# An embedding, attention and FFN tower on one core: n turned by VectorE blocks and a scratch tensor instead of DMA transposes

## The chip, the core and the metric

The kernel runs on one core of a Trainium2 chip. The core has four engines that compute, each with its own list of instructions: TensorE (PE, matmuls), VectorE (DVE), ScalarE (ACT) and GpSimd (POOL). SyncE (SP) only issues DMAs. The engines meet at semaphores. The metric is the device time of one execution in microseconds (us).

## What is computed

32 sequences of 512 tokens are embedded, and a tower is built from each; then one attention layer and one ternary FFN layer follow, each behind a layernorm and with a residual.

```python
x = emb_table[sequences] * sqrt(128) + positional_encoding       # (B, 512, 128)
x = transpose(x, (0, 2, 1))                                      # (B, 128, 512)
xc = conv1d(pad(x), conv_w) + conv_b                             # 3 taps
h = concatenate([softpos(x, spos0), softpos(xc, spos1)], axis=1) # (B, 512, 512)
# softpos(x, s): [x ; einsum('bjt,jk->bkt', softmax(x, axis=1), s)]
n = layernorm(h)
q, k, v = split(n @ w_qkv.T + b_qkv)
h = h + softmax(q @ k.T / sqrt(512)) @ v @ w_out.T + b_out
h = h + layernorm(h) @ ternary(w_ffn).T + b_ffn
```

## The kernel before

**Precision and tiles.** Everything is f32 to the eye, but a TensorE product is made from f16 halves: each operand is a high half (the value rounded to f16) and a low half (what is left), and a product is three f16 matmuls (hi x hi, hi x lo, lo x hi, lines 549 to 551). A sequence is a 512 x 512 matrix of 4 tiles of 128 rows. ScalarE makes high halves (`*_half`), and VectorE or GpSimd the low ones (`*_rest`): GpSimd for n (line 451), n2 (465), the probabilities p (458) and the channel softmax `sel` (444), VectorE for x, q and v.

**Turning.** Scores and attention need n, p and n2 also turned (row and column exchanged). `n`, `p`, `n2` and `sel` are turned by DMA transposes of the f16 halves, tile by tile, all issued by SyncE (lines 282 to 318). x goes another way: VectorE transposes 32 x 32 blocks (`turn_x`, line 1077), SyncE writes the result to a tensor in HBM (`spill_x`) and reads it back with the blocks in their places (`move_x`, four DMAs of 32 partitions each).

**The schedule.** Each engine runs a hand-written list per step; step b works on four sequences at once: attention of b, queries and values of f = b + 1, the tower and first layernorm of g = b + 2, the embedding of e = b + 3, and the FFN of b - 1. Steps 1 to 26 are a loop of pairs; the others are written out. Two sets of tiles alternate (p = 0, 1).

TensorE, in a step: convolution(g), scores(b) 0 and 1, extension(g, 0) and the transpose of the convolution, scores 2 and 3, ffn(b - 1) 0 to 3, queries(f) 0 to 2, extension(g, 1), queries 3, attend(b) 0 to 3, values(f) 0 to 3. extension(g, 1) waits for `sel_t_hi` and `sel_t_lo` of the convolution's channels.

SyncE, in a step: turn_p 0 to 3 (eight transposes), spill_x(e), turn_sel(g, 1), two stores of y, move_x(e), two more stores, turn_sel(e, 0), turn_n(g) 0 to 2, turn_n2(b, 0), turn_n(g, 3), turn_n2(b) 1 to 3. A DMA stands behind the waits of all before it.

GpSimd, in a step: add_ffn_bias(b - 1) x4 (line 482), p_rest 0 to 2 (458), sel_rest(g, 1) (444), p_rest 3, sel_rest(e, 0), the gather of the embedding rows of e + 1 (435), add_attention_bias(f) x4 (475), n_rest(g) 0 to 2 (451), n2_rest 0 (465), n_rest 3, n2_rest 1 to 3.

ScalarE takes, in the same order of work, store_conv (852), score_exp (920) and prob_half (927) for each tile, sel_half (839), query_half (909), ln1_normalise(g) x4 (885), n_half(g) (892), then ln2_guess (863, 865), ln2_normalise (898) and n2_half (905) tile by tile, store_x (845, 848) and value_half (914).

VectorE: embed (1070), ln1_stats (1117), score_shift (1167 to 1172), channel_shift and channel_softmax (1089 to 1107), add_ffn (1211), query_row_term x4 (1147, one number per row of n, which the softmax of the scores needs in the next step), query_rest (1153), ln1_scale (1130 to 1139), then for each tile add_attention (1182), ln2_stats (1189 to 1192) and ln2_scale (1199 to 1205), with x_rest (1113) ahead of add_attention 3, and value_rest (1159).

Of the kernel before, what the change touches and what calls it, by code (L numbers as in the profile page):

```python
# [13 lines left out]
P = 128  # L14
# [32 lines left out]
def lm_tower(nc, ids, emb, pos, conv_w, conv_b, spos0, spos1, w_qkv, b_qkv, w_out_t, b_out, w_ffn_t, b_ffn, out):  # L47
# [6 lines left out]
    with ctx:  # L54
# [94 lines left out]

        x_dram = nc.dram_tensor("x_turn", [P, NT, P], F32, kind="Internal").ap()  # L150
# [52 lines left out]
        n_ready, n_high, n_split = sem("n_ready"), sem("n_high"), sem("n_split")  # L203
        nt_landed = sem("nt_landed")
# [41 lines left out]
        def _(sp):  # L246
# [98 lines left out]
            def step(b, p, S=True, G=True, TW=True, FR=True):  # L345
# [68 lines left out]
        def _(pool):  # L414
# [76 lines left out]
            def step(b, p, S=True, G=True, QV=True, TW=True, FR=True, more=True):  # L491
# [960 lines left out]
```

## Time and profile before

| | |
|---|---|
| median of three runs | 1734.48 us (1733.85 to 1736.85) |
| the profiled execution | 1735.09 us, its span 1732.8 us |
| TensorE busy | 1714.7 us, 99% of the span, 7922 matmuls |
| VectorE busy | 1231.8 us, 71% |
| ScalarE busy | 911.6 us, 53% |
| GpSimd busy | 978.6 us, 56% |
| mean granted clock of TensorE | 0.997 |

The page gives the busy time of each engine in one execution. Averages hide who waits for whom, so the questions to put to the trace are: what does a repeated step look like (the busy times of a stretch), what does TensorE wait for (the waits), and how do the instructions of one step follow each other on the engines that feed it (the timelines). In a timeline a row gives start and duration; instructions on one engine overlap a little, so the next can start up to 0.1 us before the last ends.

### The profile page before, as it was taken

To read this page: it belongs to the slowest core of one execution; us is meant where nothing else is said; L and a number is where in the kernel's file an instruction comes from. 1 tells how busy PE (TensorE), PEld (TensorE's weight loads), DVE (VectorE), ACT (ScalarE), POOL (GpSimd) and SP (SyncE) were. 2 spreads that over 40 slices of the span, in tenths; PEclk is the share of its full clock that TensorE was granted. 3 is DMA by queue.
4 is the path that set the end of the run, shared out by engine and by line. 5 is a ranking of instruction groups with operands and counts; after the bars stand their busy time and mean duration, and the time that the engine had idled before them with its cause. 6 is when DMAs were issued, how large, how long until landed. Compare 5 with 4: busy or idle time off the path is not lost.

```text
span 1732.8 us, 28690 instructions
## 1 busy us (share of the span) xinstructions
PE 1714.7 (99%) x7922; PEld 786.9 (45%) x7922; DVE 1231.8 (71%) x2944; ACT 911.6 (53%) x1771; POOL 978.6 (56%) x869
## 2 busy tenths in 40 slices
PE   8989999999999999999999999999999999999999
PEld 4534444444444444444444444444444444444444
DVE  5777776777777677776777777777766777776655
ACT  4454565555455554564545555554564545555533
POOL 3355565565656565565565656565555565655444
PEclk9999999999999999999999999999999999999999
DMA  5244444444435444444444434444444445445334
GB/s 186 58 80 107 98 101 106 115 103 115 108 83 115 106 112 112 94 102 107 113 105 115 105 83 117 106 109 115 85 107 110 110 103 121 95 94 110 89 76 110
DMA packets 530900, 181.32 MB, mean 105 GB/s; under 512 B 489136, under 2 KB 505520, under 8 KB 530864
## 3 DMA queue, kind: packets, MB, share of 16 engines
q1 hardware_dynamic: 526768, 172.50, 43.0%
q0 software_dynamic: 4096, 8.40, 2.2%
q8 instruction: 16, 0.26, 0.1%
q14 instruction: 20, 0.16, 0.0%
HBM read 22.94 MB, written 41.68 MB: 37 GB/s over the span
## 4 chain that ended last, share of the span: by engine, by line
PE 88%; DVE 4%; ACT 3%; issue 2%; SPq 1%; DMA 1%; POOL 0%; ACTq 0%; DVEq 0%; POOLq 0%
PE mm L549 23%; PE mm L550 23%; PE mm L551 23%; PE mm L623 6%; PE mm L622 6%; PE fr L559 1%; PE fr L560 1%; PE fr L561 1%; PE mm L630 1%; PE mm L638 1%; PE fr L576 1%; DMA sel_t_lo<-sel_n_lo 1%; PE fr L585 1%; PE fr L578 1%; PE fr L577 1%
## 5 line engine op out<-in xcount | busy, mean ns | idle before, releaser
L465 POOL TENSOR_TENSOR n_lo<-w_sb,n_hi 128x512 f16<-128x512 f32 x128 | 148.2, 1158 | 232.7 <-ACT n_hi L905 232.5
L458 POOL TENSOR_TENSOR w_sb<-w_sb 128x512 f16<-128x512 f32 x128 | 151.7, 1186 | 198.2 <-ACT w_sb L927 198.2
L909 ACT ACTIVATE q_hi<-mm,q_bias 128x512 f16<-128x512 f32 x128 | 87.7, 687 | 244.0 <-PE mm L551 244.0
L549 PE MATMUL mm<-vo_hi,nt_hi 128*128 128x512 f16 x512 | 194.1, 379 | 1.6 <-DVE q_lo L1153 1.6
L549 PE MATMUL mm<-nt_hi,m_hi 128*128 128x512 f16 x512 | 194.9, 381 | 0.0
L550 PE MATMUL mm<-nt_lo,m_hi 128*128 128x512 f16 x512 | 194.9, 381 | 0.0
L551 PE MATMUL mm<-nt_hi,m_lo 128*128 128x512 f16 x512 | 194.6, 380 | 0.0
L920 ACT ACTIVATE w_sb<-mm,s_bias 128x512 f32<-128x512 f32 x128 | 88.0, 687 | 202.6 <-DVE s_bias L1172 202.6
L551 PE MATMUL mm<-v_hi,pt_lo 128*128 128x512 f16 x512 | 194.1, 379 | 0.0
L550 PE MATMUL mm<-v_lo,pt_hi 128*128 128x512 f16 x512 | 194.1, 379 | 0.0
L551 PE MATMUL mm<-nt_hi,q_lo 128*128 128x512 f16 x512 | 194.1, 379 | 0.0
L549 PE MATMUL mm<-v_hi,pt_hi 128*128 128x512 f16 x512 | 194.1, 379 | 0.0
L551 PE MATMUL mm<-vo_hi,nt_lo 128*128 128x512 f16 x512 | 194.1, 379 | 0.0
L549 PE MATMUL mm<-nt_hi,q_hi 128*128 128x512 f16 x512 | 194.1, 379 | 0.0
L550 PE MATMUL mm<-nt_lo,q_hi 128*128 128x512 f16 x512 | 194.1, 379 | 0.0
L550 PE MATMUL mm<-vo_lo,nt_hi 128*128 128x512 f16 x512 | 194.1, 379 | 0.0
L623 PE MATMUL mm<-tern,n2t_lo 128*128 128x512 f16 x496 | 188.0, 379 | 0.0
L622 PE MATMUL mm<-tern,n2t_hi 128*128 128x512 f16 x496 | 188.0, 379 | 0.0
L451 POOL TENSOR_TENSOR n_lo<-n,n_hi 128x512 f16<-128x512 f32 x124 | 141.4, 1162 | 65.8 <-ACT n_hi L892 65.8
L435 POOL DMA_INDIRECT gathered_sb<-in_emb,idx x128 | 135.1, 1056 | 59.1 <-issue 33.1
L1159 DVE TENSOR_TENSOR v_lo<-mm,v_hi 128x512 f16<-128x512 f32 x128 | 82.7, 686 | 115.7 <-ACT v_hi L914 115.7
L1153 DVE SCALAR_TENSOR_TENSOR q_lo<-mm,q_bias,q_hi 128x512 f16<-128x512 f32 x128 | 95.1, 748 | 82.0 <-ACT q_hi L909 80.2
(146 smaller groups left out, 3389.7 us busy)
## 6 DMA issues: line engine op xcount, KB each, us to landing
out_h<-res SPq DMA_DIRECT2D x64, 256.0 KB, 2.7
out_h<-w_sb SPq DMA_DIRECT2D x64, 256.0 KB, 2.6
x_turn<-x_blk SPq DMA_DIRECT2D x31, 256.0 KB, 2.2
x_t<-x_turn SPq DMA_DIRECT2D x124, 64.0 KB, 2.7
w_sb<-in_w_qkv SPq DMA_DIRECT2D x8, 256.0 KB, 4.5
gathered_sb<-in_emb,idx POOLq DMA_INDIRECT x128
pt_hi<-w_sb SPq DMA_TRANSPOSE x128, 2.4
pt_lo<-w_sb SPq DMA_TRANSPOSE x128, 2.4
```

The source lines that it names most:

```text
L435: nc.gpsimd.indirect_dma_start(out=gathered_sb[:, c, :], out_offset=None, in_=emb, in_offset=bass.IndirectOffsetOnAxis(ap=idx[:, c:c + 1], ...
L451: nc.gpsimd.tensor_tensor(out=n_lo[:, j, :], in0=n[:, j, :], in1=n_hi[:, j, :], op=ALU.subtract).then_inc(n_split, 1)
L458: nc.gpsimd.tensor_tensor(out=p_lo[:, j, :], in0=prob[:, j, :], in1=p_hi[:, j, :], op=ALU.subtract).then_inc(p_split, 1)
L465: nc.gpsimd.tensor_tensor(out=n2_lo[:, j, :], in0=n2[:, j, :], in1=n2_hi[:, j, :], op=ALU.subtract).then_inc(n2_split, 1)
L549: nc.tensor.matmul(dst[:, :], a_hi(c), b_hi(c), start=(c == 0), stop=False)
L550: nc.tensor.matmul(dst[:, :], a_hi(c), b_lo(c), start=False, stop=False)
L551: last = nc.tensor.matmul(dst[:, :], a_lo(c), b_hi(c), start=False, stop=(c == NT - 1))
L622: nc.tensor.matmul(dst[:, :], t_hi[:, c, half(j)], tern[:, c, :], start=(c == 0), stop=False)
L623: last = nc.tensor.matmul(dst[:, :], t_lo[:, c, half(j)], tern[:, c, :], start=False, stop=(c == NT - 1))
L909: nc.scalar.activation(q_hi[:, j, :], mm[QUERY_BANK[j]][:, :], ACT.Identity, bias=q_bias[:, j:j + 1]).then_inc(q_high, 1)
L920: nc.scalar.activation(prob[:, j, :], mm[SCORE_BANK[j]][:, :], ACT.Exp, bias=s_bias[:, j:j + 1], scale=SCALE, accum_out=p_sum[:, j:j + 1]) ...
L1153: nc.vector.scalar_tensor_tensor(out=q_lo[:, j, :], in0=mm[QUERY_BANK[j]][:, :], scalar=q_bias[:, j:j + 1], in1=q_hi[:, j, :], op0=ALU.add ...
```

## The change

n is turned the way x is. The tiles `n_hi` and `n_lo`, the eight DMA transposes per sequence and their semaphore go. In their place:

- VectorE transposes the blocks of the f32 tile n into `n_blk` (`turn_n`, four instructions, two behind ln2_stats 0 and two behind ln2_stats 1).
- SyncE writes `n_blk` to the HBM tensor `n_turn` (`spill_n`, 1 MB) and reads it back over n (`move_n`, four DMAs), the latter once the row terms have read n.
- ScalarE and GpSimd form the halves from the turned n, writing `nt_hi` and `nt_lo` directly (`nt_half`, `nt_rest`), at the end of the step's list; before, they formed the halves ahead of the turning.
- The row terms are formed in the step that normalises n, behind ln2_stats 2, and have two sets of tiles.
- Queries wait for `nt_split`, the low halves, instead of the transposes' landing.

```diff
-            def turn_n(g, p, j):
-                if j == 0 and not early(g, 2):
-                    sp.wait_ge(scores_ready, 4 * g - 4)
-                    settle()
-                sp.wait_ge(n_high, 4 * g + (j - 3))
+            def spill_n(g):
+                sp.wait_ge(n_turned, 4 * g)
                 settle()
-                sp.dma_start_transpose(nt_hi[p][:, :, half(j)], n_hi[:, j, :]).then_inc(nt_landed, 16)
-                sp.wait_ge(n_split, 4 * g + (j - 3))
+                sp.dma_start(n_dram[:, :, :], n_blk[:, :, :]).then_inc(n_spilled, 16)
+
+            def move_n(g):
+
+                sp.wait_ge(row_term_ready, 4 * g + 4)
                 settle()
-                sp.dma_start_transpose(nt_lo[p][:, :, half(j)], n_lo[:, j, :]).then_inc(nt_landed, 16)
+                sp.wait_ge(n_spilled, 16 * g)
+                settle()
+                for m in range(NT):
+                    sp.dma_start(n[m * BLK:(m + 1) * BLK, :, :],
+                                 n_dram[:, m, :].rearrange("(i p) t -> p i t", i=NT)).then_inc(n_moved, 16)
...
-            def n_rest(g, j):
-                pool.wait_ge(n_high, 4 * g + (j - 3))
-                if j == 0 and not early(g, 2):
-                    pool.wait_ge(nt_landed, 128 * g - 128)
-                nc.gpsimd.tensor_tensor(out=n_lo[:, j, :], in0=n[:, j, :], in1=n_hi[:, j, :],
-                                        op=ALU.subtract).then_inc(n_split, 1)
+            def nt_rest(g, p, c):
+                pool.wait_ge(nt_high, 4 * g + (c - 3))
+                nc.gpsimd.tensor_tensor(out=rows(nt_lo[p][:, c, :]), in0=turned_n(c), in1=rows(nt_hi[p][:, c, :]),
+                                        op=ALU.subtract).then_inc(nt_split, 1)
...
-            def n_half(g, j):
-                act.wait_ge(n_ready, 4 * g + (j + 1))
-                if j == 0 and not early(g, 2):
-                    act.wait_ge(nt_landed, 128 * g - 128)
-                nc.scalar.activation(n_hi[:, j, :], n[:, j, :], ACT.Copy).then_inc(n_high, 1)
+            def nt_half(g, p, c):
+                if c == 0:
+                    act.wait_ge(n_moved, 64 * g)
+                    if not early(g, 2):
+                        act.wait_ge(scores_ready, 4 * g - 4)
+                nc.scalar.activation(rows(nt_hi[p][:, c, :]), turned_n(c), ACT.Copy).then_inc(nt_high, 1)
...
+                if early(b, 1):
+                    for c in range(NT):
+                        nt_half(f, 1 - p, c)
...
+            def turn_n(g, j):
+                dve.wait_ge(n_ready, 4 * g + (j + 1))
+                if j == 0 and not early(g, 2):
+                    dve.wait_ge(n_spilled, 16 * g - 16)
+                nc.vector.transpose(
+                    n_blk[:, :, :].rearrange("p m (c j b) -> p j c m b", c=NT, j=NT)[:, j].bitcast(U32),
+                    n[:, j, :].rearrange("p (c m a) -> p c m a", c=NT, m=NT).bitcast(U32)).then_inc(n_turned, 1)
```

What this does to the lists. On GpSimd, from the attention bias of one step (`attn_bias`) to the last low half of p of the next (`w_sb<-w_sb`); `n_lo<-n,n_hi` is n_rest, `n_lo<-w_sb,n_hi` is n2_rest, `nt_lo` the new nt_rest. Before:

```order
L475 TENSOR_TENSOR res<-h,attn_bias 128x512 x4
L451 TENSOR_TENSOR n_lo<-n,n_hi 128x512 x3
L465 TENSOR_TENSOR n_lo<-w_sb,n_hi 128x512
L451 TENSOR_TENSOR n_lo<-n,n_hi 128x512
L465 TENSOR_TENSOR n_lo<-w_sb,n_hi 128x512 x3
L482 TENSOR_TENSOR w_sb<-w_sb,b_ffn_sb 128x512 x4
L458 TENSOR_TENSOR w_sb<-w_sb 128x512 x3
```

The same stretch of GpSimd's list after the change:

```order
L482 TENSOR_TENSOR res<-h,attn_bias 128x512 x4
L472 TENSOR_TENSOR n_lo<-w_sb,n_hi 128x512 x4
L458 TENSOR_TENSOR nt_lo<-n,nt_hi 128x512 x4
L489 TENSOR_TENSOR w_sb<-w_sb,b_ffn_sb 128x512 x4
L465 TENSOR_TENSOR w_sb<-w_sb 128x512 x3
```

The four subtractions on n moved from ahead of those on n2 to behind them, directly ahead of the FFN bias and the low halves of p.

On SyncE, from turn_sel(e, 0) on to the first transpose of p of the next step. Before, the list ran:

```order
L293 DMA_TRANSPOSE nt_hi<-n_hi 128x4x128
L296 DMA_TRANSPOSE nt_lo<-n_lo 128x4x128
L315 DMA_TRANSPOSE n2t_hi<-n_hi 128x4x128
L318 DMA_TRANSPOSE n2t_lo<-n_lo 128x4x128
L293 DMA_TRANSPOSE nt_hi<-n_hi 128x4x128
L296 DMA_TRANSPOSE nt_lo<-n_lo 128x4x128
L315 DMA_TRANSPOSE n2t_hi<-n_hi 128x4x128
L318 DMA_TRANSPOSE n2t_lo<-n_lo 128x4x128
```

After the change the same place reads:

```order
L289 DMA_TRANSPOSE sel_t_hi<-sel_n_hi 128x4x128
L292 DMA_TRANSPOSE sel_t_lo<-sel_n_lo 128x4x128
L297 DMA n_turn<-n_blk 128x2048
L326 DMA_TRANSPOSE n2t_hi<-n_hi 128x4x128
L329 DMA_TRANSPOSE n2t_lo<-n_lo 128x4x128
L326 DMA_TRANSPOSE n2t_hi<-n_hi 128x4x128
L329 DMA_TRANSPOSE n2t_lo<-n_lo 128x4x128
L306 DMA n<-n_turn 32x4x512 x4
L326 DMA_TRANSPOSE n2t_hi<-n_hi 128x4x128
L329 DMA_TRANSPOSE n2t_lo<-n_lo 128x4x128
```

The transposes of n are gone; one spill stands ahead of those of n2, and the four moves stand between tile 1 and tile 2 of n2.

On VectorE, at the second tile of the attention output; before:

```order
L1189 BN_STATS stats<-res 128x6
L1191 MEMSET spare 128x1
L1192 BN_AGGR mv<-stats 128x2
L1182 SCALAR_TENSOR_TENSOR res<-mm,p_rcp,res 128x512
L1199 TENSOR_SCALAR rstd<-mv,rstd 128x1
```

and after:

```order
L1196 BN_STATS stats<-res 128x6
L1198 MEMSET spare 128x1
L1199 BN_AGGR mv<-stats 128x2
L1146 STREAM_TRANSPOSE n_blk<-n 128x4x4x32 x2
L1189 SCALAR_TENSOR_TENSOR res<-mm,p_rcp,res 128x512
L1206 TENSOR_SCALAR rstd<-mv,rstd 128x1
```

Two block transposes came in ahead of add_attention 1. Two more stand ahead of add_attention 2, and the four row terms, which stood behind add_ffn, stand ahead of x_rest.

In the list of ScalarE the four halves of n moved behind value_half 3, ahead of store_conv of the next step. For the first sequence that is turned this way (g = 1, whose queries come in step 0) ScalarE's halves stand in step 0 behind the first prob_half, and VectorE's block transposes and row terms ahead of x_rest(2).

## Rows read from the trace of the kernel before

**Rows 1.** Busy times of stretches: us, busy (count) by engine, clock, DMA share, GB/s.

```profile
708.82:760.85 52.03, 52.03 (x245) 23.84 (x244) 37.57 (x96) 29.55 (x57) 30.67 (x27) 1.00 0.47 108
108.52:113.20 4.68, 4.68 (x12) 1.66 (x13) 1.83 (x7) 1.10 (x3) 4.36 (x5) 0.50 0.62 145
```

**Rows 2.** Waits of TensorE from 140 to 1600 us.

```profile
PE fr L576 <- DMA sel_t_lo<-sel_n_lo: 2.0, 3, 1.2
```

**Rows 3.** Timeline, TensorE: start, us, engine, line, operation [idle before, releaser].

```profile
108.52 0.61 PE L576 MATMUL fr<-sel_t_hi,spos_hi 128*128 128x512 f16 x1 [6.39 <-DMA sel_t_lo<-sel_n_lo]
...
736.89 0.38 PE L576 MATMUL fr<-sel_t_hi,spos_hi 128*128 128x512 f16 x1
```

**Rows 4.** Timeline of VectorE, at 60 and from 703 to 745 us.

```profile
60.48 1.52 DVE L1147 CUSTOM_DVE_ANT_0 junk<-n,key_row,bqbk 128x512 f32<-128x512 f32 x1
...
703.84 0.69 DVE L1113 TENSOR_TENSOR x_lo<-x_t,x_hi 128x512 f16<-128x512 f32 x1 [2.23 <-ACT h L848]
704.45 0.74 DVE L1182 SCALAR_TENSOR_TENSOR w_sb<-mm,p_rcp,w_sb 128x512 f32<-128x512 f32 x1
...
706.71 0.18 DVE L1192 BATCH_NORM_AGGREGATE mv<-stats 128x2 f32<-128x6 f32 x1
...
713.90 0.69 DVE L1070 SCALAR_TENSOR_TENSOR xe<-gathered_sb,pos_sb 128x512 f32<-128x512 f32 x1
...
718.64 0.70 DVE L1077 STREAM_TRANSPOSE x_blk<-xe 128x512 uint32<-128x512 uint32 x1
719.27 0.65 DVE L1167 TENSOR_REDUCE s_max<-mm 128x1 f32<-128x512 f32 x1
...
731.28 0.74 DVE L1147 CUSTOM_DVE_ANT_0 junk<-n,key_row,bqbk 128x512 f32<-128x512 f32 x1
...
734.33 0.75 DVE L1153 SCALAR_TENSOR_TENSOR q_lo<-mm,q_bias,q_hi 128x512 f16<-128x512 f32 x1
...
743.02 0.75 DVE L1182 SCALAR_TENSOR_TENSOR res<-mm,p_rcp,res 128x512 f32<-128x512 f32 x1 [1.14 <-PE mm L551]
...
744.55 0.18 DVE L1192 BATCH_NORM_AGGREGATE mv<-stats 128x2 f32<-128x6 f32 x1
```

**Rows 5.** Timeline of ScalarE, in step 0 and at 707 to 713 us.

```profile
91.65 0.61 ACT L833 ACTIVATE chan<-chan 128x512 f32<-128x512 f32 x1
...
706.95 0.63 ACT L905 ACTIVATE n_hi<-w_sb 128x512 f16<-128x512 f32 x1
...
712.92 0.70 ACT L852 ACTIVATE h<-fr,conv_b_sb 128x512 f32<-128x512 f32 x1
```

**Rows 6.** Timeline of GpSimd, at 60 and from 707 to 750 us.

```profile
59.79 1.66 POOL L444 TENSOR_TENSOR sel_n_lo<-chan,sel_n_hi 128x512 f16<-128x512 f32 x1 [1.29 <-ACT sel_n_hi L839]
...
707.65 1.15 POOL L465 TENSOR_TENSOR n_lo<-w_sb,n_hi 128x512 f16<-128x512 f32 x1 [4.12 <-ACT n_hi L905]
...
712.78 5.39 POOL L482 TENSOR_TENSOR w_sb<-w_sb,b_ffn_sb 128x512 f32<-128x512 f32 x4
718.67 1.17 POOL L458 TENSOR_TENSOR w_sb<-w_sb 128x512 f16<-128x512 f32 x1 [0.50 <-ACT w_sb L927]
...
746.69 3.40 POOL L451 TENSOR_TENSOR n_lo<-n,n_hi 128x512 f16<-128x512 f32 x3
```

**Rows 7.** Timeline of SyncE's issues, at 106 and from 719 to 733 us.

```profile
105.91 1.20 SPq L285 DMA_TRANSPOSE sel_t_lo<-sel_n_lo  x1
...
719.93 1.19 SPq L307 DMA_TRANSPOSE pt_lo<-w_sb  x1
...
729.91 1.20 SPq L307 DMA_TRANSPOSE pt_lo<-w_sb  x1
731.22 0.51 SPq L261 DMA_DIRECT2D x_turn<-x_blk  x1
...
733.25 1.19 SPq L285 DMA_TRANSPOSE sel_t_lo<-sel_n_lo  x1
```

**Rows 8.** A DMA of 1 MB: queue, KB, median us from issue to landing.

```profile
w_sb<-in_w_out_t SPq DMA_DIRECT2D x1, 1024.0 KB, 8.1
```

More of the change, by code:

```diff
@@ L114, in lm_tower @@
         n = sb("n", [P, NT, T])
-        n_hi = sb("n_hi", [P, NT, T], F16)
-        n_lo = sb("n_lo", [P, NT, T], F16)
+        n_blk = sb("n_blk", [P, NT, T])
         junk = sb("junk", [P, T])
-        row_term = sb("row_term", [P, NT])
+        row_term = [sb(f"row_term{p}", [P, NT]) for p in range(2)]
         nt_hi = [sb(f"nt_hi{p}", [P, NT, T], F16) for p in range(2)]
@@ L202, in lm_tower @@
         n_scale_ready = sem("n_scale_ready")
-        n_ready, n_high, n_split = sem("n_ready"), sem("n_high"), sem("n_split")
-        nt_landed = sem("nt_landed")
+        n_ready, nt_high, nt_split = sem("n_ready"), sem("nt_high"), sem("nt_split")
+        n_turned = sem("n_turned")
+        n_spilled = sem("n_spilled")
+        n_moved = sem("n_moved")
         row_term_ready = sem("row_term_ready")
@@ L235, in rows, with turned_n @@
             return tile.rearrange("p (j i b) -> p j i b", j=NT, i=NT)
+        def turned_n(c):
+            return n[:, :, :].rearrange("p i (c j b) -> p c j i b", c=NT, j=NT)[:, c]
         def moved_rows():
@@ L509, in step @@
                     add_attention_bias(f, 1 - p)
+                if S:
+                    for j in range(NT):
+                        n2_rest(b, j)
                 if TW:
-                    n_rest(g, 0)
-                    n_rest(g, 1)
-                    n_rest(g, 2)
-                if S:
-                    n2_rest(b, 0)
-                if TW:
-                    n_rest(g, 3)
-                if S:
-                    n2_rest(b, 1)
-                    n2_rest(b, 2)
-                    n2_rest(b, 3)
+                    for c in range(NT):
+                        nt_rest(g, p, c)
             step(-1, 1, S=False, G=False)
@@ L984, in _ @@
                 ln1_normalise(1, 1, j)
-            for j in range(NT):
-                n_half(1, j)
             store_x(2, 0)
@@ L996, in step @@
                 prob_half(b, 0)
+                if early(b, 1):
+                    for c in range(NT):
+                        nt_half(f, 1 - p, c)
                 if FR:
@@ L1048, in step @@
                     value_half(f, 3)
+                if TW:
+                    for c in range(NT):
+                        nt_half(g, p, c)
             step(0, 0, tiles=(1, 2, 3, 0))
@@ L1140, in ln1_scale, with query_row_term @@
                                                in1=root, op0=ALU.mult, op1=ALU.mult).then_inc(n_scale_ready, 1)
-            def query_row_term(f, j):
-                if j == 0:
-                    dve.wait_ge(n_ready, 4 * f + 4)
-                else:
+            def turn_n(g, j):
[5 more added lines that the diff above has]
+                    n[:, j, :].rearrange("p (c m a) -> p c m a", c=NT, m=NT).bitcast(U32)).then_inc(n_turned, 1)
+            def query_row_term(f, p, j):
+                dve.wait_ge(n_ready, 4 * f + (j + 1))
+                if j > 0:
                     dve.wait_ge(row_term_ready, 4 * f + j)
@@ L1312, in _ @@
             ln1_scale(1)
+            for j in range(NT):
+                turn_n(1, j)
+                query_row_term(1, 1, j)
             x_rest(2)
@@ L1351, in step @@
                 if QV:
-                    for j in range(NT):
-                        query_row_term(f, j)
                     for place in range(NT - 1):
@@ L1364, in step @@
                 ln2_stats(b, p, 0)
+                if TW:
+                    turn_n(g, 0)
+                    turn_n(g, 1)
                 add_attention(b, p, 1)
@@ L1367, in step @@
                 ln2_stats(b, p, 1)
+                if TW:
+                    turn_n(g, 2)
+                    turn_n(g, 3)
                 add_attention(b, p, 2)
@@ L1370, in step @@
                 ln2_stats(b, p, 2)
+                if TW:
+                    for j in range(NT):
+                        query_row_term(g, p, j)
                 if FR:
```

41 lines of the change are left out of this document (17 added, 24 removed).

## The prediction

> **What bounds the kernel now.** I read the busy times of one repeated step first. From one convolution to the next, 708.82 to 760.85, TensorE works 52.03 of 52.03 us at a granted clock of 1.00, while VectorE works 37.6, ScalarE 29.6 and GpSimd 30.7 [rows 1]. That is 245 matmuls, 0.216 us apart. The reader should see that nothing taken from another engine can make a step shorter: a change can only shift when an operand arrives, and it costs time once an arrival is later than TensorE's turn. So I looked next for the arrival with the least room. The waits of TensorE name it: in the repeated part it waits for one thing alone, the transposed `sel_t_lo`, 3 times, 2.0 us together and 1.2 at most [rows 2], and in step 0 it waits 6.39 us for the same tile [rows 3]. `sel_t_lo` of extension(g, 1) comes through four queues: GpSimd's p_rest, SyncE's eight p transposes, the x spill, two `sel` transposes. In the step shown the last of these is issued at 733.25 [rows 7] and lands 2.61 later (105.91 to 108.52 in step 0 [rows 3, 7]), at 735.86; TensorE starts extension(g, 1) at 736.89 [rows 3]. **Room: about 1.0 us.** Whatever delays p_rest(b, 0) by more than what SyncE can absorb is paid.
>
> **The change, part by part.**
> Removed: per step, eight n transposes of SyncE at 1.31 us of issue (729.91 to 731.22 [rows 7]), 10.5 us, and four row terms ahead of query_rest (731.28 to 734.33, 3.05 us [rows 4]). Neither was waited for by TensorE, and I cost their removal at nothing: the transposes lie behind the `sel` ones of their step, and the row terms stand where VectorE waits for queries anyway. TensorE's list is the same.
> Added on VectorE: four block transposes. The nearest row is the one of x, 718.64 to the next at 719.27, 0.63 us [rows 4]; 2.52 per step, two behind the statistics of tile 0 and two behind those of tile 1. Each waits for n_ready, and behind it are queued add_attention(1) to (3), x_rest and value_rest. The row terms, 3.05, now stand between the statistics of tile 2 and x_rest.
> Added on SyncE: one spill and four moves. The spill waits for all four block transposes, with the n2 transposes behind it. The moves wait for the row terms and the spill, with two n2 tiles and the next step's p transposes behind them.
> Moved on ScalarE: the four halves of n go from the middle of the step to its end, behind value_half(3), and wait there for the moves. Behind them are store_conv and the next step's exponentials.
> Moved on GpSimd: the four subtractions go behind n2_rest(3), ahead of four add_ffn_bias and p_rest(b, 0). In the kernel before they ran while GpSimd had nothing that `sel` needed. Now they stand in the queue that has the least room.
>
> **The sum is a loop** of one step, from extension(g, 1) to the next one. (a) TensorE from 736.89 until VectorE's add_attention(0) starts, 743.02: 6.13 [rows 3, 4]. (b) Tile 0 with its statistics, 743.02 to 744.55 and 0.10 to the next start: 1.63. (c) Two block transposes: 1.26. (d) Tile 1 with scale and statistics, as 704.45 to 706.71, and 0.10: 2.36. (e) Two transposes: 1.26. (f) Tile 2: 2.36. (g) Row terms: 3.05. (h) x_rest, 703.84 to 704.45: 0.61 [rows 4]. (i) From add_attention(3) through both n2 normalisations and the v halves until ScalarE is free for its next instruction, 704.45 to 712.92, a stretch in which each step waits only for the one before: 8.47 [rows 4, 5]. (j) First half of n and its handing on, as 706.95 to 707.65: 0.70 [rows 5, 6]. (k) Four subtractions 1.12 apart (three take 3.40, one 1.15): 4.48. (l) Four add_ffn_bias: 5.39. (m) p_rest(0) and handing on, 718.67 to 719.93: 1.26 [rows 6, 7]. (n) Six issues of p transposes at 1.31: 7.86. (o) From the last of these to sel_lo, 729.91 to 733.25: 3.34. (p) Landing: 2.61. **Sum 52.77**, against 52.03: TensorE waits 0.74 us in every step.
> Two collisions come on top. A row term that meets a GpSimd subtraction took 1.52 (60.48) instead of 0.74, and the GpSimd instruction that met a row term took 1.66 (59.79) instead of 1.15 [rows 4, 6]: prices 0.78 and 0.51. Both will happen. n2_rest(1) can start 3.20 after add_attention(2) (704.45 to 706.95, where the half starts, and 0.70 [rows 4, 5]), which is 0.84 after the first row term (d: 2.36), so it falls among the four. The next step's embed, which also reads two tiles of SBUF, starts 0.98 after the v halves (712.92 to 713.90 [rows 4, 5]), 0.28 after the first subtraction on n (j: 0.70); it waits for that, and the second subtraction for it. Both cost between 0 and these prices; since the arrivals lie some 0.1 us inside the other instruction, not at its start, I take 1.1 for the two. The four block transposes I let pass freely: the one at 718.64 ran 0.70 beside a GpSimd subtraction of 1.17 (718.67) [rows 4, 6].
> The Trainium skill, page "SBUF — State Buffer", section "Who interferes with whom", says that a VectorE instruction with two SBUF inputs contends with a GpSimd instruction that reads SBUF, the later one waiting until the other is done, and that one with a single SBUF input does not. The rows named agree on both halves. With this rule the loop is 53.87, without it 52.77; it is the rule that speaks against this change, which takes the row terms out of a quiet place.
> So a step takes 53.87 us, 1.84 more. It repeats in steps 1 to 28 (step 29 spills no x and embeds nothing): 28 x 1.84 = **51.5 us**.
> **Step 0** has its own. ScalarE is free behind the first half of the probabilities at 91.65 [rows 5]; then (j), (k), (m), (n), (o), (p) without (l): 91.65 + 0.70 + 4.48 + 1.26 + 7.86 + 3.34 + 2.61 = 111.90 instead of 108.52: **3.4 us**. The queries of step 0 wait for the same four subtractions, but ahead of that and inside it. Bounds: 0 and 5.2 (j and k in full).
> Total: the profiled execution took 1735.09 us, with 2.3 outside its span of 1732.8; 1735.09 + 51.5 + 3.4 = 1790.0. It lies 0.6 above the median of the runs, so **1789.4**.
>
> **What is unknown.** The halves and subtractions now read n in pieces of 32 elements. ScalarE reads x so at no visible price; for GpSimd no row shows it. Bounds 1.12 and 1.35 (a fourth of 5.39, f32 out [rows 6]) each; I take 1.12 as the operation is the same. The moves are four transfers of 256 KB at once; 1 MB of weights took 8.1 us [rows 8]. From the moves' first issue to the first half of n I count 0.61 + 8.47, 9.1 us: one microsecond of room. A second loop runs through store_conv: (b) to (i) with the first collision are 21.8, four halves (0.63 at most) and store_conv (0.70 [rows 5]) bring its end to 25.0 us after add_attention(0) starts, while TensorE reaches extension(g, 0) after 117 matmuls, 25.2. It is as good as level, and shares VectorE's part with the first loop; waits of 1.84 at extension(g, 1) give it no more room, so it shows as soon as VectorE is later than laid.
>
> **The rivals.**
> - *The loop without collisions*: 52.77, 28 x 0.74 + 3.4 = 24.1, 1758.6. For it: instants decide, and mine carry 0.1 us of error each. Against it: GpSimd has two long strings in which to be met.
> - *GpSimd slower on pieces*: 4 x 0.2 more per step, 28 x 0.8 = 22 more, 1812.
> - *The moves land late*: if 1 MB needs 11 us here, ScalarE waits 1.7 more in each step, 1837. Against it: eight transposes fewer load the same engines.
> - *The clock falls*: after the wait of 6.39 us TensorE ran at 0.50 of its clock, the lower of its two levels, 1.2 GHz, for 4.68 us [rows 1, 3], a loss of 2.3; in the repeated part, with waits of up to 1.2 us [rows 2], the step shown ran at 1.00. If waits of 1.84 brought that fall in every step: 28 x 2.3 = 64 more, 1854.
> - *No wait in the loop*: if my handovers are too long by 0.74 or more and nothing collides, only step 0 pays: 1737.9, no change.
> - *Faster*: the freed SyncE and the freed place in VectorE's first half let `sel_t_lo` come sooner, provided the halves of n come before n2_rest(3) leaves GpSimd, so that the subtractions fill idle time. Then the 2.0 us in the repeated part go and some 3 of the 6.39: 1729. Against it: the halves stand behind value_half(3) in ScalarE's list.
>
> **How the numbers follow.** Forecast 0.52, loop without collisions 0.16, GpSimd slower 0.12, late moves 0.05, clock 0.03, no wait 0.08, faster 0.04. The range takes in the first three, with 6 us to either side for handovers: 1752 to 1822, leaving out 0.20. 0.2% is 3.5 us, about what a measurement of this kernel can tell from no change: faster 0.04, same 0.08, slower 0.88.
>
> **What would show it.** Right: TensorE waits about 28 times for `sel_t_lo`, 1 to 2 us each; a step of 53 to 54.5 us; GpSimd goes from n2_rest(3) through eight instructions to p_rest(0) without idling; SyncE issues the p transposes back to back behind the first p_lo; row terms with a maximum near 1.5. Wrong: waits for h_conv_ready or by ScalarE for the moves (second loop, late moves), block transposes far from 0.70, subtractions far from 1.15, or a step of 52.03.

## The result, and the profile after

The changed kernel takes 1834.96 us (median of four runs, 1833.06 to 1836.38) beside 1734.89 us for the kernel before on the same chip (median of four, 1734.48 was that of three): ratio 1.058, 95% interval 1.0568 to 1.0593. It is slower, as forecast, but by 100 us and not by 55, and lies above the range of 1752 to 1822. The span of the profiled execution is 1834.6 us, 101.8 more than before.

The page after has TensorE at 95% where it was at 99%, with the same 7922 matmuls:

```profile
PE 1742.8 (95%) x7922; PEld 783.0 (43%) x7922; DVE 1313.1 (72%) x3068; ACT 914.1 (50%) x1771; POOL 976.5 (53%) x869
```

Its waits from 140 to 1600 us (us in total, times, longest), which answer to [rows 2]:

```profile
PE fr L577 <- DMA sel_t_lo<-sel_n_lo: 43.5, 26, 4.1
PE mm L550 <- ACT w_sb L922: 13.2, 26, 0.7
PE mm L623 <- ACT w_sb L922: 7.7, 12, 0.7
PE fr L577 <- ACT h L853: 0.6, 1, 0.6
```

Where there were three waits for `sel_t_lo` there are 26, one in every step. New are those for ScalarE's exponentials (L922, score_exp), which free the PSUM banks of the scores for the FFN and the queries. The wait that I had named for the second loop, for the convolution's activation (L853), shows once.

Busy times of stretches, as [rows 1] (us, busy (count) by engine, clock, DMA share, GB/s): one repeated step, then twice the stretch from extension(g, 1) to add_attention(0), in a step with a clock loss and in one without:

```profile
753.01:807.97 54.96, 52.50 (x245) 23.64 (x244) 40.69 (x96) 28.35 (x55) 30.76 (x28) 1.00 0.51 119
562.59:568.75 6.16, 6.16 (x21) 2.49 (x22) 2.03 (x11) 2.12 (x5) 1.36 (x2) 0.72 0.80 239
619.10:625.25 6.15, 6.15 (x29) 2.85 (x30) 3.29 (x14) 3.79 (x7) 0.39 (x1) 1.00 0.79 238
```

A step takes 54.9 us, 2.9 more than before; I had said 53.87. The median of the 24 steps from 240 to 1550 us is 54.92, and four of them are at 56.6. In those the clock fell right after the wait for `sel_t_lo`: in the second row TensorE got through 21 matmuls where it gets through 29 at a clock of 1.00.

The three waits of TensorE in two neighbouring steps (start, us, engine, line, operation [idle before, releaser]):

```profile
717.65 0.39 PE L623 MATMUL mm<-tern,n2t_hi 128*128 128x512 f16 x1 [0.64 <-ACT w_sb L922]
720.28 0.39 PE L550 MATMUL mm<-nt_hi,m_hi 128*128 128x512 f16 x1 [0.73 <-ACT w_sb L922]
729.05 0.39 PE L577 MATMUL fr<-sel_t_hi,spos_hi 128*128 128x512 f16 x1 [0.83 <-DMA sel_t_lo<-sel_n_lo]
...
784.00 0.39 PE L577 MATMUL fr<-sel_t_hi,spos_hi 128*128 128x512 f16 x1 [2.15 <-DMA sel_t_lo<-sel_n_lo]
```

Steps of two kinds alternate: one waits 0.64, 0.73 and 0.83 us, the next a little for the exponentials and 2.15 for `sel_t_lo`. Both take 54.9. What sets a step, then, is the arrival of `sel_t_lo`, and the other waits only eat from the same sum. The instructions of the loop can be read one by one. VectorE, as [rows 4]:

```profile
735.20 0.75 DVE L1189 SCALAR_TENSOR_TENSOR w_sb<-mm,p_rcp,w_sb 128x512 f32<-128x512 f32 x1 [1.15 <-PE mm L552]
...
736.91 1.30 DVE L1146 STREAM_TRANSPOSE n_blk<-n 128x512 uint32<-128x512 uint32 x2
738.14 0.71 DVE L1189 SCALAR_TENSOR_TENSOR w_sb<-mm,p_rcp,w_sb 128x512 f32<-128x512 f32 x1
...
744.00 0.72 DVE L1154 CUSTOM_DVE_ANT_0 junk<-n,key_row,bqbk 128x512 f32<-128x512 f32 x1
744.64 0.08 DVE L1154 DVE_READ_ACCUMULATOR2_ANT row_term<- 128x1 f32 x1
744.87 1.68 DVE L1154 CUSTOM_DVE_ANT_0 junk<-n,key_row,bqbk 128x512 f32<-128x512 f32 x1
...
748.28 0.69 DVE L1113 TENSOR_TENSOR x_lo<-x_t,x_hi 128x512 f16<-128x512 f32 x1
...
758.34 1.44 DVE L1070 SCALAR_TENSOR_TENSOR xe<-gathered_sb,pos_sb 128x512 f32<-128x512 f32 x1
```

GpSimd, as [rows 6]:

```profile
744.85 1.16 POOL L472 TENSOR_TENSOR n_lo<-w_sb,n_hi 128x512 f16<-128x512 f32 x1 [2.38 <-ACT n_hi L907]
...
758.07 4.95 POOL L458 TENSOR_TENSOR nt_lo<-n,nt_hi 128x512 f16<-128x512 f32 x4 [0.82 <-ACT nt_hi L894]
762.98 5.42 POOL L489 TENSOR_TENSOR w_sb<-w_sb,b_ffn_sb 128x512 f32<-128x512 f32 x4
768.34 2.29 POOL L465 TENSOR_TENSOR w_sb<-w_sb 128x512 f16<-128x512 f32 x2
```

SyncE's issues, as [rows 7]:

```profile
769.60 1.19 SPq L318 DMA_TRANSPOSE pt_lo<-w_sb  x1
770.99 1.19 SPq L315 DMA_TRANSPOSE pt_hi<-w_sb  x1
772.29 1.20 SPq L318 DMA_TRANSPOSE pt_lo<-w_sb  x1
...
777.67 1.20 SPq L318 DMA_TRANSPOSE pt_lo<-w_sb  x1
...
781.02 1.20 SPq L292 DMA_TRANSPOSE sel_t_lo<-sel_n_lo  x1
```

The reader should see one unbroken chain, 729.05 to 784.00: TensorE, VectorE from 735.20, through ScalarE to GpSimd at 758.07, GpSimd without a gap to 768.34, SyncE from 769.60 to 781.02, and 2.98 us until the tile has landed. These are the letters (a) to (p) of the prediction. The second row term meets n2_rest(1), 744.87 against 744.85, and takes 1.68. The embedding meets the subtractions on n and takes 1.44 (0.69 in [rows 4]). Both had been forecast. The letters in that step, and as the mean over all 29 intervals between one extension(g, 1) and the next:

| part of the loop | predicted | this step | mean of 29 |
|---|---|---|---|
| (a) TensorE to add_attention(0) | 6.13 | 6.15 | 6.70 |
| (b) to (f) three tiles and four turns | 8.87 | 8.80 | 8.79 |
| (g) row terms, with their collision | 3.83 | 4.28 | 4.29 |
| (h) to (j) | 9.78 | 9.79 | 9.80 |
| (k) four nt_rest | 4.48 (+0.3 of the collision) | 4.91 | 4.90 |
| (l), (m) | 6.65 | 6.62 | 6.59 |
| (n) six issues of p transposes | 7.86 | 8.07 | 8.17 |
| (o) | 3.34 | 3.35 | 3.40 |
| (p) landing | 2.61 | 2.98 | 2.94 |
| sum | 53.87 with collisions | 54.95 | 55.57 |

(The two collisions together had been put at 1.1; the table lays 0.78 of it at (g) and 0.32 at (k). The columns are rounded, so they add up to within 0.05.)

### The profile page after: what moved, and what is told of

The parts are those of the page before. It is cut to its first block and busy times, and to the rows that moved or that the text cites. A ratio compares the mean times of both kernels' runs of the same rounds, so it can differ in the third digit from the quotient of the medians.

```text
span 1834.6 us, 28593 instructions
## 1 busy us (share of the span) xinstructions
PE 1742.8 (95%) x7922; PEld 783.0 (43%) x7922; DVE 1313.1 (72%) x3068; ACT 914.1 (50%) x1771; POOL 976.5 (53%) x869
## 5 line engine op out<-in xcount | busy, mean ns | idle before, releaser
L550 PE MATMUL mm<-nt_hi,m_hi 128*128 128x512 f16 x512 | 200.0, 391 | 14.4 <-ACT w_sb L922 13.5
L551 PE MATMUL mm<-nt_lo,m_hi 128*128 128x512 f16 x512 | 199.6, 390 | 0.0
L552 PE MATMUL mm<-nt_hi,m_lo 128*128 128x512 f16 x512 | 199.4, 389 | 0.0
L922 ACT ACTIVATE w_sb<-mm,s_bias 128x512 f32<-128x512 f32 x128 | 87.9, 687 | 191.6 <-DVE s_bias L1179 191.6
L458 POOL TENSOR_TENSOR nt_lo<-n,nt_hi 128x512 f16<-128x512 f32 x124 | 152.1, 1258 | 43.1 <-ACT nt_hi L894 43.1
L444 POOL DMA_INDIRECT gathered_sb<-in_emb,idx x128 | 122.5, 957 | 58.8 <-issue 32.7
```

Source lines behind the costliest of these rows:

```text
L444: nc.gpsimd.indirect_dma_start(out=gathered_sb[:, c, :], out_offset=None, in_=emb, in_offset=bass.IndirectOffsetOnAxis(ap=idx[:, c:c + 1], ...
L458: nc.gpsimd.tensor_tensor(out=rows(nt_lo[p][:, c, :]), in0=turned_n(c), in1=rows(nt_hi[p][:, c, :]), op=ALU.subtract).then_inc(nt_split, 1)
L550: nc.tensor.matmul(dst[:, :], a_hi(c), b_hi(c), start=(c == 0), stop=False)
L551: nc.tensor.matmul(dst[:, :], a_hi(c), b_lo(c), start=False, stop=False)
L552: last = nc.tensor.matmul(dst[:, :], a_lo(c), b_hi(c), start=False, stop=(c == NT - 1))
L922: nc.scalar.activation(prob[:, j, :], mm[SCORE_BANK[j]][:, :], ACT.Exp, bias=s_bias[:, j:j + 1], scale=SCALE, accum_out=p_sum[:, j:j + 1]) ...
```

## Experiments

The edits are against the changed kernel where nothing else is said. Each ratio is against runs of the kernel before made in the same session, whose medians lay between 1737.5 and 1738.6. Beside the 1834.96 above, where the kernel before took 1734.89, a time given here is 3 to 4 us too long, and the ratios are the better measure.

**e1: one wait less ahead of a row term.**

```diff
-                dve.wait_ge(n_ready, 4 * f + (j + 1))
-                if j > 0:
+                if j == 0:
+                    dve.wait_ge(n_ready, 4 * f + 4)
+                else:
                     dve.wait_ge(row_term_ready, 4 * f + j)
```

> Edit: row term j > 0 waits only for row term j - 1; the wait for n_ready stands before the first alone (all four tiles of n have long been normalised). Theory (one loop of 54.93 us from extension(g, 1) to the next binds every repeated step, and the second wait ahead of a row term costs 0.12 us of issue each, three times): the four row terms take 3.9 us instead of 4.29, the step 54.6, about 10 us less in all: 1825. Rival 1 (the row terms are slow here because of the spill and the transposes around them, not because of the wait): still 4.29, no change, 1835. Rival 2 (the step is set by something the row terms aren't in): row terms at 3.9, step at 54.93, 1835.

Measured: 1827.86 us, ratio 1.0516 (1.0499 to 1.0534). The row terms of one step:

```profile
742.81 0.08 DVE L1155 DVE_READ_ACCUMULATOR2_ANT row_term<- 128x1 f32 x1
742.93 0.75 DVE L1155 CUSTOM_DVE_ANT_0 junk<-n,key_row,bqbk 128x512 f32<-128x512 f32 x1
...
743.72 1.52 DVE L1155 CUSTOM_DVE_ANT_0 junk<-n,key_row,bqbk 128x512 f32<-128x512 f32 x1
```

From the read of one sum to the next row term it is 0.12 us instead of 0.23, and the term that meets GpSimd takes 1.52 instead of 1.68: (g) fell from 4.29 to 3.80. That half of the theory holds. In time the four runs did what was expected, 7 us less in the median and 11 by the ratios, where the expectation had about 10. The profiled execution does not show how: it is the slowest of the four (1833.55, the others 1826.77 to 1828.08), and in it the step did not follow. Its median is 55.0, because the landing (p) grew from 2.87 to 3.33 (medians of 24 waits each), and with it the waits for `sel_t_lo`, from 43.5 to 66.9 us, while those for the exponentials went. It is 2.9 us shorter than that of the changed kernel, and that comes from steps 1 and 2 (56.6 and 58.0 instead of 58.5 and 60.4). So in this execution a term of the loop was gained and lost again at its last link. Why the landing grew is not shown, and what the three faster runs did is not either.

**e2: two of GpSimd's biases behind the first low halves of p.**

```diff
-                    for j in range(NT):
-                        add_ffn_bias(b - 1, 1 - p, j)
+                    add_ffn_bias(b - 1, 1 - p, 0)
                 if S:
                     p_rest(b, 0)
+                if G:
+                    add_ffn_bias(b - 1, 1 - p, 1)
+                    add_ffn_bias(b - 1, 1 - p, 2)
+                if S:
                     p_rest(b, 1)
+                if G:
+                    add_ffn_bias(b - 1, 1 - p, 3)
+                if S:
                     p_rest(b, 2)
```

> Edit: on GpSimd alone, add_ffn_bias 0, p_rest 0, add_ffn_bias 1 and 2, p_rest 1, add_ffn_bias 3, p_rest 2 in place of all four biases ahead of p_rest 0. Theory (two loops: one through GpSimd, SyncE and sel_t_lo at 54.93 us, one through VectorE and ScalarE's exponentials at 38.72 or 39.94 from add_attention(0) to the queries plus 13.92 on TensorE, mean 53.25): p_lo(0) is issued 4.0 us earlier, then SyncE follows ScalarE's p halves and sel_t_lo comes 1.9 earlier; the step is 53.1 to 53.4, TensorE's waits for sel_t_lo shrink to under 0.5 and its clock stays up: 1780 to 1788. Rival 1 (one loop only, TensorE is the bound again once p_rest(0) is early): 52.0 to 52.4 a step, 1750 to 1760. Rival 2 (the p transposes or their data in flight set the arrival, GpSimd's queue does not): no change, 1835.

Measured: 1788.25 us, ratio 1.029 (1.0266 to 1.0314). Nothing is taken away here, three biases only stand elsewhere in GpSimd's list, and 47 us go. From step 3 on the steps take 54.2 and 53.5 by turns, none is at 56, and the waits for `sel_t_lo` from 140 to 1600 us are halved (20.5 us where they were 43.5):

```profile
PE fr L583 <- DMA sel_t_lo<-sel_n_lo: 20.5, 26, 2.5
PE mm L556 <- ACT w_sb L928: 13.3, 27, 0.7
```

Rival 2 (GpSimd's queue does not matter) and rival 1 (TensorE is the bound again at once) both fall. The steps came out 0.5 above what I expected, as some 0.8 us of wait for `sel_t_lo` stays.

**e3: `sel` turned ahead of the last tile of p.**

```diff
                 if S:
-                    for j in range(NT):
-                        turn_p(b, j)
-                if FR:
-                    spill_x(e)
+                    turn_p(b, 0)
+                    turn_p(b, 1)
+                    turn_p(b, 2)
                 if TW:
                     turn_sel(g, 1)
+                if S:
+                    turn_p(b, 3)
+                if FR:
+                    spill_x(e)
```

> Edit: on SyncE alone, turn_sel(g, 1) ahead of turn_p(b, 3) and of the x spill. Theory (two loops): sel_t_lo is issued 3.35 us earlier, its loop falls to 51.6, under TensorE's own 52.03, and what is left is the loop through VectorE and the exponentials: 53.0 to 53.4 a step, with waits of TensorE for ScalarE's exponentials and none for sel_t_lo: 1778 to 1788. Rival 1 (the queue to sel_t_lo is the only bound): 52.03 a step, 1745. Rival 2 (p_t of tile 3, now 2.7 us later, is waited for by attend(b, 0) instead): waits for pt_t of 1 to 2 us, 1800 to 1835.

Measured: 1764.47 us, ratio 1.0152 (1.0134 to 1.0169). All waits from 140 to 1600 us:

```profile
PE mm L553 <- ACT w_sb L925: 13.3, 27, 0.7
PE mm L626 <- ACT w_sb L925: 7.7, 12, 0.7
PE mm L553 <- DMA pt_lo<-w_sb: 0.5, 1, 0.5
```

Not one wait for `sel_t_lo` is left, and the steps take 53.87 and 52.64 by turns: the two numbers of the theory. This is the second loop by itself, 53.25 on average. (25 steps x 1.22 are 30 us over the kernel before. The profiled spans differ by 30.0, the medians of the session by 26; my total in the expectation, 1778 to 1788, took too little off.) Seventy of the hundred microseconds (74 by the ratios) thus hung on the place of two transposes in SyncE's queue, and with the waits the clock losses went too: mean granted clock 0.997 instead of 0.989.

**e4: row terms back in their old place.** The moves bring n back over `n_blk`, so that n may stay. The edit of e1 is in it too.

```diff
-                sp.wait_ge(row_term_ready, 4 * g + 4)
-                settle()
...
-                    sp.dma_start(n[m * BLK:(m + 1) * BLK, :, :],
+                    sp.dma_start(n_blk[m * BLK:(m + 1) * BLK, :, :],
...
                 if QV:
+                    for j in range(NT):
+                        query_row_term(f, 1 - p, j)
...
-                if TW:
-                    for j in range(NT):
-                        query_row_term(g, p, j)
```

> Edit: the row terms go back to their place ahead of query_rest in the next step. For that the moves bring the turned n back over n_blk instead of over n, and no longer wait for the row terms; everything else of the change stays (block transposes, spill, moves, halves and subtractions at the end of the step, eight DMA transposes fewer). Theory (both loops run through the four row terms, 4.29 us): the loops fall to 50.6 and 49, under TensorE's 52.03, so that only step 0 pays: 52.03 a step, 1735 to 1742. Rival 1 (the four subtractions in GpSimd's string ahead of p_rest(0), 4.9 us, are the price whatever VectorE does): at least 53.5 a step, 1775 or more. Rival 2 (the spill and the moves cost by their traffic): TensorE waits 1 us or more in steps, 1760 or more.

Measured: 1809.68 us, ratio 1.043 (1.0399 to 1.046), with a median step of 54.13. The theory had said 1735 to 1742 and fell. VectorE:

```profile
890.81 0.71 DVE L1186 SCALAR_TENSOR_TENSOR res<-mm,p_rcp,res 128x512 f32<-128x512 f32 x1
...
895.44 0.69 DVE L1109 TENSOR_TENSOR x_lo<-x_t,x_hi 128x512 f16<-128x512 f32 x1 [2.23 <-ACT h L847]
```

ScalarE, and SyncE's issue of the moves:

```profile
905.41 2.19 ACT L890 ACTIVATE nt_hi<-n_blk 128x512 f16<-128x512 f32 x4 [0.78 <-DMA n_blk<-n_turn]
```

```profile
897.78 1.94 SPq L304 DMA_DIRECT2D n_blk<-n_turn  x4
```

Two things stand in for the row terms. x_rest waits 2.23 us for ScalarE, as it did in the kernel before [rows 4]; in the changed kernel the row terms filled that very wait (no wait ahead of 748.28). So of 4.29 us only 1.98 are gained (4.63 from add_attention(2) to x_rest instead of 6.61). And with VectorE earlier, the moves are late: ScalarE waits 0.78 us for them, 7.6 us after their first issue at 897.78. The rest of the loop is as it was, 53.62 in this step. The rival, that GpSimd's subtractions in the string are a price of their own, stands.

**e5: e1 and e3 together.**

> Edit: e1 and e3 together (one wait less ahead of three row terms, and turn_sel(g, 1) ahead of turn_p(b, 3) on SyncE). Theory (with sel_t_lo early, what binds is the loop through VectorE, 53.87 and 52.64 by turns; the 1.22 between them comes from a gap of 2.4 us that VectorE has once per loop iteration ahead of the embedding, and that gap was gone in e1, whose list is six waits shorter per iteration): both kinds of step take 52.64 - 0.4 = 52.2, 1737 to 1742. Rival 1 (the gap comes from the timing of the steps, not from the length of the list, and comes back once TensorE isn't held up by sel_t_lo): 53.4 and 52.2 by turns, 1750 to 1756. Rival 2 (the waits cost nothing in this loop): as e3, 1764.

Measured: 1738.49 us, ratio 1.0002 (0.9992 to 1.0011), steps of 52.16 from 292 us on. Once `sel_t_lo` is early, three waits less per step are worth 26 us: some 0.5 us in each step, and the 1.22 us in every second one. The latter is the gap of VectorE, told below.

**e6: e4 and e3 together.**

> Edit: e4 and e3 together (row terms in their old place, moves over n_blk, turn_sel(g, 1) ahead of turn_p(b, 3)). Theory (e4 was held only by the string from add_attention through the moves' landing, GpSimd and SyncE to sel_t_lo, 53.6 us, of which this takes 3.35): 50.3, so TensorE is the bound at 52.03 in every repeated step, with no wait for sel_t_lo, and step 0 pays less too: 1726 to 1731, 0.3 to 0.6% faster than before. Rival 1 (another arrival is next, the probabilities' transposes or the exponentials): 52.3 to 53 a step, 1740 to 1758. Rival 2 (spill and moves slow the other transfers): waits for pt_t_lo or n2t, above 1740.

Measured: 1730.42 us, ratio 0.9953 (0.9939 to 0.9967). It is faster than both kernels. One repeated step and step 0:

```profile
656.92:708.94 52.02, 52.02 (x245) 23.85 (x243) 38.33 (x96) 28.40 (x55) 30.65 (x27) 1.00 0.53 124
81.77:133.34 51.57, 46.98 (x212) 21.07 (x211) 39.89 (x92) 26.46 (x52) 24.52 (x22) 0.97 0.52 108
```

TensorE waits for nothing from 140 to 1600 us; the wait for `sel_t_lo` in step 0 is 4.6 us. The string that made e4 slow is still there, only the room at its end is larger.

**e7: the kernel before, with the edit of e3 alone.**

> Edit: the kernel before with the one move on SyncE of e3 (turn_sel(g, 1) ahead of turn_p(b, 3) and of the x spill), and nothing else. Theory (room at sel_t_lo is what every variant lacks; it grows from 1.0 to 4.3 us): the waits of the repeated part, 2.0 us, go, and of the 6.39 in step 0 some 3.3 go, with part of the clock loss after it: 1727 to 1731, 0.2 to 0.45% faster. Rival 1 (attend(b, 0) waits for the last transposes of p instead): 1735 or slower. If e6 is no faster than this one, turning n by VectorE has brought nothing, and the gain of e6 is that of the SyncE order alone.

Measured: 1733.13 us, ratio 0.9967 (0.9955 to 0.9979). Most of e6's gain is to be had without touching n. Each run of e6 (1729.09 to 1731.35) is faster than each of e7 (1732.38 to 1734.49), by 2.7 us in the medians, but in the traces no repeated step is: both kernels take 52.02 in each, and step 1 begins at 133.34 us in e6 and at 137.50 in e7. So turning n by VectorE gives nothing in the repeated steps, and the difference lies ahead of step 1. There, in e7, the wait for `sel_t_lo` is 3.0 us, and one of 4.9 for `q_lo` follows. VectorE and GpSimd show a third collision:

```profile
110.65 5.28 DVE L1133 SCALAR_TENSOR_TENSOR rstd<-mv,rstd 128x4 f32<-128x4 f32 x1 [0.68 <-ACT rstd L868]
```

```profile
110.98 4.92 POOL L478 TENSOR_TENSOR w_sb<-h,attn_bias 128x512 f32<-128x512 f32 x4
```

A VectorE instruction on 128 x 4 elements, which takes 0.16 us at its quickest, ends 0.03 us behind the last of four GpSimd instructions in a row, and it stands ahead of the `q_lo` that TensorE waits for. In e6 the same instruction took 2.33 us, in the kernel before 2.66, and TensorE did not wait there. Whether that is owed to the new turning or to where the instants happen to fall no run separates.

**e8: the kernel before with more waits on VectorE.**

```diff
                 else:
                     dve.wait_ge(row_term_ready, 4 * f + j)
+                if j > 0:
+                    dve.wait_ge(n_ready, 4 * f + 4)
+                else:
+                    dve.wait_ge(xe_ready, f + 1)
+                dve.wait_ge(h_x_ready, f + 1)
```

> Edit: the kernel before with eight more waits per step in VectorE's list, all long satisfied, ahead of the row terms; no other instruction. Theory (the gap of 2.4 us ahead of the embedding in every second step comes from the length of VectorE's loop body, which this makes as long as in the changed kernel): the gap appears in the kernel before too, its row terms take 0.9 to 1.2 us more for the waits, and as VectorE has room there TensorE loses at most 1 us in every second step: 1735 to 1750. Rival (the gap belongs to the changed order of work, such as the embedding's operands or GpSimd's reads): no gap, 1735.

Measured: 1738.43 us, ratio 1.0005 (0.9995 to 1.0015). There is no gap, so eight waits more in the list do not bring it by themselves. The edit fell short of the expectation, though: it makes the loop body 320 instructions long, and that of the changed kernel has 332 (below). The row terms stayed 0.79 apart, although each had two more waits, long satisfied. Here they stand behind the wait for the term before; in the changed kernel the extra one stands ahead of it. So it isn't any extra wait that costs 0.11. What makes the difference stays open.

**e9: the gather behind add_attention_bias.**

```diff
-                if more:
-                    gather(e + 1)
                 if QV:
                     add_attention_bias(f, 1 - p)
+                if more:
+                    gather(e + 1)
```

> Edit: in the changed kernel, on GpSimd, the gather of the embedding rows of e + 1 behind add_attention_bias instead of ahead of it. Theory (the landing of sel_t_lo takes 2.9 us in a repeated step instead of the 2.61 of step 0 because the gather's four DMAs, issued from 777.9 to 782.6 in the step shown, are on their way together with it): the landing falls to 2.5 to 2.6, the step from 54.93 to 54.6, 8 to 12 us in all: 1823 to 1828. Rival (the landing is what the transposes of p ahead of it make it): the landing stays at 2.8 to 3.0, 1835.

Measured: 1853.49 us, ratio 1.0655 (1.0638 to 1.0673): slower than the changed kernel by 13 us by the ratios, where 8 to 12 less were expected. The landing fell as the theory says, to 2.54 (median of 23 waits) from 2.87. But GpSimd now comes to n2_rest(0) and (1) late and in a row, and both meet one row term. VectorE and GpSimd:

```profile
746.08 3.51 DVE L1154 CUSTOM_DVE_ANT_0 junk<-n,key_row,bqbk 128x512 f32<-128x512 f32 x1
```

```profile
746.76 2.28 POOL L472 TENSOR_TENSOR n_lo<-w_sb,n_hi 128x512 f16<-128x512 f32 x2
```

The row term of 0.75 us takes 3.51, and (g) 5.4 to 6.1. TensorE then also waits for the convolution's activation (39.2 us, 24 times): the second loop by the door that I had named.

**e10, e11 and e12: VectorE's loop shifted in its list.** e10 and e11 are e5, e12 is the kernel before, with satisfied waits ahead of the loop (9, 15 and 30 instructions more).

> Edit: e5 with 18 satisfied waits (9 more instructions) on VectorE, once, long ahead of the loop; the loop itself is that of e5. Theory (the gap of 2.4 us at VectorE's loop start depends on where the body begins in its list; in the changed kernel the loop began at instruction 261 of its list, in e5 at 252): begins at 261 here, the gap is back, the steps are 53.4 and 52.2 by turns, 1750 to 1758. Rival (it depends on the body's length, 332 instructions against 326, or on where it ends, 593 against 578): no gap, 1738.

> Edit: e5 with 30 satisfied waits (15 more instructions) on VectorE ahead of the loop: the body runs from 267 to 593, and ends where that of the changed kernel ended. If the place of the end decides: gap and 1750 to 1758 here, none in e10. If the place of the beginning decides: gap in both. If the length decides: gap in neither, 1738.

> Edit: the kernel before with 60 satisfied waits (30 more instructions) on VectorE ahead of its loop, which then runs from 265 to 577 instead of 235 to 547. If the place of the beginning decides: the gap of 2.4 us ahead of every second embedding shows in the kernel before too; VectorE has some room there, so 1735 to 1745. Otherwise no gap and 1735.

Measured: 1739.47 (1.0007, 0.9997 to 1.0018), 1753.45 (two runs; 1.0086, 1.0065 to 1.0106) and 1738.80 (1.0004, 0.9993 to 1.0014). VectorE's embeddings in e11, where the body ends at instruction 593:

```profile
617.57 1.43 DVE L1073 SCALAR_TENSOR_TENSOR xe<-gathered_sb,pos_sb 128x512 f32<-128x512 f32 x1
...
672.01 1.39 DVE L1073 SCALAR_TENSOR_TENSOR xe<-gathered_sb,pos_sb 128x512 f32<-128x512 f32 x1 [2.19 <-issue]
```

Only there is the gap back, with steps of 53.38 and 52.17. The place of the end decides, not that of the beginning (e10, e12). The length is no cause by itself either: e11's body is as long as e10's.

## Why the prediction was right in direction and wrong in size

**What bounds the kernel**, the room of 1.0 us at `sel_t_lo`, and the loop that eats it: right. TensorE waits for `sel_t_lo` once in every step, 26 times from 140 to 1600 us. All sixteen letters are in the trace in their order, and e3 shows by taking it away that the last of them, SyncE's queue to `sel_t_lo`, was worth 70 us.

**The parts.** Right were the block transposes (1.23 for two, from start to next start, where 1.26 was laid), the moves (no wait of ScalarE; the microsecond of room that I gave them is just what e4 lacks), GpSimd's pieces of 32 elements (e4: four take 4.50 us) and both collisions. They cost 0.93 for the row term and 0.45 for the four nt_rest, 1.38 together against 1.1; one VectorE instruction can pay for two of GpSimd's (e9) and even be held until four have ended (e7). The Trainium skill, page "SBUF — State Buffer", section "Who interferes with whom", has such collisions as a rule. The trace agrees with it. Step 0 cost 3.1 us (111.62 against 108.52) where I had 3.4.

**What was mis-sized**, over the 29 intervals from one extension(g, 1) to the next: they lasted 1611.4 us (111.62 to 1723.04), where 29 x 53.87 are 1562.2. The 49.2 us between are

- (a) and the clock, 16.4 us (the first 2.3 of them are in the kernel before too). After the wait for `sel_t_lo` the granted clock fell in eight of the 29 intervals: in the first three (8.48, 8.39 and 9.09 us instead of 6.14) and in five later ones (7.83 or 7.84). I had this as a rival of all or nothing, 28 x 2.3 with a chance of 0.03. It came in part, as an addition to the likeliest case. This is the step of the prediction that failed most: waits of about 2 us have a clock risk, and the forecast sum held none of it.
- (g), 13.3 us. I took the four row terms at 3.05 from a place where each has one wait. The diff gives three of them a second one, and e1 shows 0.11 us for it each time, and a longer collision.
- (p), 9.6 us. I took the landing from step 0 (2.61), where nothing else is under way. In a repeated step the gather's DMAs fly beside it: 2.9, and 2.54 without them (e9). They are not the whole of it, as e1 has the same gather and 3.33.
- (n), 9.1 us. I took 1.31 per issue. From a low half to the next high half it is 1.39 (769.60 to 770.99), from a high to a low 1.30, and in four of the intervals the six take 8.7 to 9.0.
- The other letters sum to 0.8.

Beside this I counted 28 steps and there are 29 (the last takes 54.57): 1.84. And of the time before, 5.2 us were waits and a lower clock that the changed kernel does not pay on top. 51.5 + 1.84 + 49.2 - 5.2 is 97.3; the intervals grew by 1611.4 - 1514.0 = 97.4 (108.52 to 1622.54 before). With 3.1 in step 0 and 1.3 behind the last extension(g, 1) these are the 101.8 by which the span grew.

**The unknowns and rivals.** The second loop I called "as good as level"; it is not. It takes 53.25 us by itself (e3), through the exponentials rather than store_conv, and 0.6 of that is the gap at VectorE's loop start. Under the first loop it cost nothing. "Loop without collisions", "GpSimd slower on pieces", "late moves" and "no wait" fell. Two slips of the working decided nothing: in "late moves", 11 us less the 9.1 counted leave 1.9 of wait and not 1.7, and 6 us above 1812 are 1818, where the range went to 1822. "Faster" was wrong for this kernel, and yet its thought, that an earlier `sel_t_lo` gives 5 us back, is what e6 and e7 do.

## What to carry to other kernels

When a change makes an arrival late, the cost per step is the whole length of the loop through that arrival less the bound's own time, so each term of the loop must come from a row taken under the same load: same number of waits, same transfers in flight. Waits of some 2 us on TensorE should be charged a share of clock loss, not none or all. And look first at what stands ahead of the late transfer in its queue: two transposes moved ahead of two others and of a spill gave back 70 of 100 us here, and the same move made even the kernel before 0.3% faster.

## What the runs showed of the hardware beyond this

- **A gap where VectorE's loop begins again.** In the changed kernel VectorE stood 2.2 to 2.7 us ahead of every second embedding of the loop, with nothing that it waited for:

```profile
705.91 1.23 DVE L1070 SCALAR_TENSOR_TENSOR xe<-gathered_sb,pos_sb 128x512 f32<-128x512 f32 x1 [2.35 <-issue]
```

  The page's table of DMA queues (packets, MB, share) shows what it is. The changed kernel has

```profile
q14 instruction: 79, 0.65, 0.1%
```

  and the kernel before

```profile
q14 instruction: 20, 0.16, 0.0%
```

  e3 and e11, with the gap, have 79 packets too; e1, e5 and e10, without it, have 19, e8 and e12 have 20. By the queue's name these are fetches of instructions, some 60 packets over the loop. By the compiled lists of VectorE, loop bodies that run from instruction 235 to 547, 243 to 563, 252 to 578, 261 to 587 and 265 to 577 have no gap; 261 to 593 and 267 to 593 have it. The traces agree with these places: up to the first embedding of the loop they hold 11 records of VectorE fewer than the place of the beginning (250 in the changed kernel and in e10, 241 in e5, 256 in e11, 224 in the kernel before), and from one such embedding to the next one fewer than the body is long (331 in the changed kernel, 325 in e5, e10 and e11). The Trainium skill, page "Runtime: NRT & Kernel Launch", section "Instruction fetch mechanics", says that a taken branch to a place outside the two pages that are held forces a fetch. The runs agree with that in so far as the place of the end decides; where the pages begin they don't show, only that an end at 587 is still free and one at 593 is not.
- **The clock.** Whether it falls is not told by the wait alone. In the changed kernel waits of 2.06, 2.10 and 2.16 us were followed by a fall (0.72 in the 6.15 us behind them) and waits of 2.14, 2.27 and 3.38 us were not (1.00), and in e1 waits for `sel_t_lo` of 2.4 us lost it while one of 3.0 did not.
- **Issue of a transpose behind a large write.** Straight behind the spill of 1 MB the first two n2 transposes took 1.99 and 1.42 us to issue instead of 1.20, and much the same in every step of the loop:

```profile
741.86 0.34 SPq L297 DMA_DIRECT2D n_turn<-n_blk  x1
742.39 1.99 SPq L326 DMA_TRANSPOSE n2t_hi<-n_hi  x1
744.50 1.42 SPq L329 DMA_TRANSPOSE n2t_lo<-n_lo  x1
```

  Nothing waited for them here.
